# Four-layer transformer slice on eight cores: two MoE stages gated on the token side, the last six stages in one program, the output in four stores

**Trace summary.** One profiled execution on the slowest core, in us unless ns is written; L12 is line 12 of the kernel. 1 busy time (PEld: TensorE's weight loads), 2 busy tenths in 40 slices (PEclk: granted clock), 3 DMA queues, 4 the chain that ended last, 5 costly groups with the idle time before them and its releaser, 6 DMA issues. The chain is left out here.

```text
span 351.0 us, 4932 instructions; the slowest of 8 cores (346.3 to 351.0 us)
## 1 busy us (share of the span) xinstructions
PE 314.3 (90%) x1814; PEld 202.2 (58%) x1814; DVE 180.8 (52%) x603; ACT 153.3 (44%) x295; POOL 39.5 (11%) x58
## 2 busy tenths in 40 slices
PE   4999989999689998999886999889998998999991
PEld 3567988884267673322553678423257687787430
DVE  0077898155564584015254665501435998661454
ACT  1056577445063237653153655676324320445230
POOL 9103236210040000000000000000002000000041
PEclk9989999999989999999989999999998999999797
DMA  7996000000000000000000000000000000000001
GB/s 177 307 321 220 3 1 2 2 0 0 3 1 2 0 1 2 1 0 0 2 0 0 2 0 3 0 2 0 0 2 1 1 2 0 0 2 0 0 0 31
DMA packets 4874, 9.56 MB, mean 27 GB/s; under 512 B 1009, under 2 KB 3825, under 8 KB 4594
## 3 DMA queue, kind: packets, MB, share of 16 engines
q1 hardware_dynamic: 3490, 8.13, 7.4%
q10 hardware_dynamic: 1360, 1.11, 1.2%
HBM read 8.98 MB, written 0.26 MB: 26 GB/s over the span
## 5 line engine op out<-in xcount | busy, mean ns | idle before, releaser
L182 PE MATMUL banks<-zeros 128*128 128x256 f32 x372 | 95.9, 413 | 6.0 <-PEq L195 5.1
L182 PEld LDWEIGHTS banks<-zeros 128*128 128x128 f32 x372 | 74.0, 205 | 22.1 <-issue 8.3
L478 PE MATMUL banks<-moe_xt,img_moe 64*128 64x512 f32 x152 | 41.3, 635 | 3.4 <-ACT moe_hid L680 1.9
L680 ACT ACTIVATE moe_hid<-banks,img_moe 128x1024 f32<-128x1024 f32 x32 | 35.0, 1113 | 20.2 <-PE banks L478 19.6
L723 PE MATMUL banks<-moe_hid,img_moe 128*64 128x512 f32 x128 | 31.0, 605 | 0.0
L175 ACT ACT_TABLE_LOAD x17 | 21.8, 1283 | 15.2 <-PEq L195 15.0
L478 PEld LDWEIGHTS banks<-moe_xt,img_moe 64*128 64x128 f32 x152 | 11.8, 185 | 23.9 <-ACT moe_hid L680 16.7
L648 DVE SCALAR_TENSOR_TENSOR moe_wy<-banks,img_moe,moe_cwb 128x1024 f32<-128x1024 f32 x6 | 7.7, 1283 | 33.1 <-PE banks L723 33.1
L161 ACT ACTIVATE ve<-mv,eps 128x4 f32<-128x4 f32 x20 | 6.0, 298 | 39.1 <-DVE mv L140 39.1
L723 PEld LDWEIGHTS banks<-moe_hid,img_moe 128*64 128x64 f32 x128 | 7.8, 136 | 19.9 <-issue 18.2
L893 PE MATMUL banks<-img_moe,moe_hid 128*128 128x512 f32 x32 | 16.8, 680 | 0.0
(11 more groups left out here) (292 smaller groups left out, 497.2 us busy)
## 6 DMA issues: line engine op xcount, KB each, us to landing
img_moe<-image_moe SPq DMA_DIRECT2D x2, 1582.0 KB, 16.4
img_moe<-image_moe SPq DMA_DIRECT2D x1, 937.0 KB, 20.3
img_moe<-image_moe SPq DMA_DIRECT2D x1, 710.0 KB, 12.5
raw<-x ACTq DMA_DIRECT2D x2, 256.0 KB, 8.2
raw<-x SPq DMA_DIRECT2D x2, 256.0 KB, 8.9
img_attn<-image_attn SPq DMA_DIRECT2D x1, 451.0 KB, 18.6
img_attn<-image_attn SPq DMA_DIRECT2D x1, 434.0 KB, 11.7
img_attn<-image_attn SPq DMA_DIRECT2D x1, 385.0 KB, 11.8
```

The costliest lines, as they stand in the source:

```text
L182: nc.tensor.matmul(bank[:, 0:256], mem.zeros[:, 0:128], mem.zeros[:], start=True, stop=True)
L478: last = nc.tensor.matmul(banks[:, 512 * r:512 * r + 512], w1[rows_of(r), 128 * chunk:128 * chunk + 128], xt[rows_of(r), 0:512], start=Tru ...
L680: nc.scalar.activation(hid[:, n % RING], HB[n % 2][:], ACT.Relu if relu else ACT.Gelu, bias=b1[:, chunk:chunk + 1]).then_inc(S["hid_ready" ...
```

**Old kernel.**

| of the profiled execution | |
|---|---|
| its own time; span of the slowest core (core 5) | 352.83 us; 351.0 us |
| spans of the other seven cores | 346.3 to 347.9 us |
| mean granted TensorE clock, core 5; the others | 0.965; 0.973 to 0.984 |
| busy: TensorE, VectorE, ScalarE, GpSimd | 314.3 (90%), 180.8 (52%), 153.3 (44%), 39.5 us (11%) |
| matmuls on zeros (L182), within TensorE's busy time | 95.9 us |
| moe1, first hidden-layer matmul to last write of `h` | 131.68 to 174.14 us |
| one chunk of the hidden layer; one unit of the second layer, on TensorE | 1.13 us; 1.94 us |
| eight 128x128 transposes in a row (L1040, attn2) | 1.09 us |
| eviction of a 128x1024 chunk by ScalarE (L680) | 1.11 us |
| GpSimd sum of two 128x512 tiles (L1115) | 1.27 us |
| granted clock in 131.7:173.7, in 176:178 and in 266:268 | 1.00, 0.55, 0.50 |

**Task.**

```python
def _L1_ffn_ref(x, Wg, bg, W1, b1, W2, b2):      # moe1; moe2 is the same with gelu
    E, K, H = 8, 2, 256
    gate_scores = jnp.einsum('bsd,ed->bse', x, Wg) + bg
    topk_scores, topk_idx = jax.lax.top_k(gate_scores, K)
    topk_probs = jax.nn.softmax(topk_scores, axis=-1)
    combine = jnp.sum(topk_probs[..., None] * jax.nn.one_hot(topk_idx, E, dtype=x.dtype), axis=-2)
    out = jnp.zeros_like(x)
    for e in range(E):
        h = jax.nn.relu(jnp.einsum('bsd,hd->bsh', x, W1[e]) + b1[e])
        y = jnp.einsum('bsh,dh->bsd', h, W2[e]) + b2[e]
        out = out + combine[..., e:e + 1] * y
    return out

h = h + _L1_ffn_ref(_layernorm(h, axis=-1), ...)   # moe1
h = h + _L2_attn_ref(_layernorm(h, axis=-1), ...)  # attn2
h = h + _L2_ffn_ref(_layernorm(h, axis=-1), ...)   # moe2
h = h + _L3_attn_ref(_layernorm(h, axis=-1), ...)  # attn3
h = h + _L3_ffn_ref(_layernorm(h, axis=-1), ...)   # moe3, then the output is stored
```

**Change tried.** In `moe1` and `moe2` the gate is no longer turned or spread. ScalarE evicts each pair's outputs with the bias added (`keep_outputs`), TensorE transposes them to tokens on partitions (`turn_outputs`), VectorE multiplies them by the gate there (`weigh`), and GpSimd adds them to `h` for three of the four pairs; VectorE does so for the last. The second layer begins after four chunks of the hidden layer instead of eight. The six stages from `attn1` on form one program, whose tiles are carved out of two SBUF tensors (`Room`), one for attention and one for MoE; the barriers between the layers are gone, a stage waits for `kept` of the one before, and the waits for the weights are all in the first program. In `attn3` VectorE's memsets and constants come after the layer norm. `stage_out` is gone: the output is stored in four parts from within `moe3`, two of them after the first half of `h`. The numbers of filling matmuls change by one to four per stage. Lines taken out stand in the functions above; the diff shows mostly those put in.

```diff
+        for name in ("attn1", "moe1", "attn2", "moe2", "attn3", "moe3"):
+            sp.wait_ge(mem.loaded[name], 16)
...
-        step(nc.vector.tensor_tensor(cw[:], hot[:, 0], hot[:, 1], ALU.add))
+        ins = nc.vector.tensor_tensor(cw[:], hot[:, 0], hot[:, 1], ALU.add)
+        if whole:
+            ins.then_inc(S["weights_ready"], 1)
+            return
...
+    PAIRS, CHUNKS, UNITS, RING = E // 2, 2 * E, E, 6
+    LAST = PAIRS - 1
...
+    sb = mem.moe_room.clear()
...
+    ys = sb("ys", [128, 2, L])
+    prod = sb("prod", [128, 2, TT, 2, C])
...
+        "hidden", "hid_ready", "half_experts", "experts", "ys_ready", "y_turned", "weighed", "added", "summed", "kept"))
...
+    Y, YT = mem.pairs[2], mem.pairs[3]
     def chunk_of(n):
...
+    def cols(r):
+        return slice(512 * r, 512 * r + 512)
+    def tokens_of(p, part):
+        return prod[:, p % 2, :, part].rearrange("p (r k) c -> p r k c", r=2)
+    h_by_parity = mem.h[:, 0].rearrange("p (k r) c -> p r k c", r=2)
     def on_pool(pool):
...
+        for p in range(LAST):
+            pool.wait_ge(S["weighed"], p + 1)
+            for part in range(2):
+                if 2 * p + part:
+                    pool.wait_ge(S["added"], 2 * p + part)
+                nc.gpsimd.tensor_tensor(h_by_parity, h_by_parity, tokens_of(p, part), ALU.add).then_inc(S["added"], 1)
     def on_vector(dve):
...
+        gate_vector(nc, dve, mem, S, gate, mem.pairs[2].rearrange("p (r x) -> p r x", r=2)[:, :, 0:TT // 2 * E], w("br"),
+                    whole=True)
+        dve.wait_ge(S["weights_ready"], 1)
+        def weigh(p, tiles):
+            nc.vector.tensor_tensor(prod[:, p % 2, tiles], YT.rearrange("p (j e c) -> p j e c", e=2, c=C)[:, tiles],
+                                    gate.cw[:, tiles, 2 * p:2 * p + 2].unsqueeze(3).to_broadcast(
+                                        [128, tiles.stop - tiles.start, 2, C]), ALU.mult).then_inc(S["weighed"], 1)
+        for p in range(LAST):
+            dve.wait_ge(S["y_turned"], p + 1)
+            if p >= 2:
+                dve.wait_ge(S["added"], 2 * p - 2)
+            weigh(p, slice(0, TT))
+        dve.wait_ge(S["added"], 2 * LAST)
+        for r in range(2):
+            dve.wait_ge(S["y_turned"], LAST + 1 + r)
+            weigh(LAST, slice(4 * r, 4 * r + 4))
+            half = h_by_parity[:, r]
+            dve.wait_ge(S["weighed"], LAST + 1 + r)
+            nc.vector.tensor_tensor(half, half, tokens_of(LAST, 0)[:, r], ALU.add).then_inc(S["summed"], 1)
+            dve.wait_ge(S["summed"], r + 1)
+            nc.vector.tensor_tensor(half, half, tokens_of(LAST, 1)[:, r], ALU.add).then_inc(S["kept"], 1)
     def on_scalar(act):
...
         def evict(n):
...
+        def keep_outputs(p, at):
+            act.wait_ge(S["experts"], p + 1 + (at.start > 0))
+            nc.scalar.activation(ys[:, p % 2, at], Y[:, at], ACT.Identity, bias=b2[:, p:p + 1]).then_inc(S["ys_ready"], 1)
+        for n in range(3):
...
+        evict(3)
+        for u in range(1, UNITS):
+            for n in (2 * u + 2, 2 * u + 3):
+                if n < CHUNKS:
+                    evict(n)
+            if u % 2 and u < UNITS - 1:
+                p = u // 2
+                if p >= 2:
+                    act.wait_ge(S["y_turned"], p - 1)
+                keep_outputs(p, slice(0, L))
+        act.wait_ge(S["y_turned"], LAST - 1)
+        for r in range(2):
+            keep_outputs(LAST, cols(r))
     def on_tensor(pe):
...
+        fill(nc, mem, mem.bank[4], 19 if relu else 10)
...
+        def half_unit(u, r):
+            p, part = u // 2, u % 2
+            for e in range(2):
+                at = C * (4 * p + 2 * e + part)
+                last = nc.tensor.matmul(Y[C * e:C * e + C, cols(r)], w2[:, at:at + C], hid[:, (2 * u + e) % RING, cols(r)],
+                                        start=(part == 0), stop=(part == 1))
+            return last
         def unit(u):
...
+            if u == 0:
+                pe.wait_ge(S["gate"], 1)
+            elif u % 2 == 0:
+                pe.wait_ge(S["ys_ready"], u // 2)
...
+            half_unit(u, 0)
+            half_unit(u, 1).then_inc(S["experts" if u % 2 else "half_experts"], 1)
+        def turn_outputs(p, r):
...
+                at = 512 * r + 128 * k
+                last = nc.tensor.transpose(YT[:, at:at + 128], ys[:, p % 2, at:at + 128], mem.ident[:])
...
+        def turn(p):
+            pe.wait_ge(S["ys_ready"], p + 1)
+            if p:
+                pe.wait_ge(S["weighed"], p)
+            turn_outputs(p, 0)
+            turn_outputs(p, 1).then_inc(S["y_turned"], 1)
...
+        for n in range(1, 4):
...
+        unit(0)
+        for u in range(1, UNITS - 2):
+            hidden(2 * u + 2)
+            hidden(2 * u + 3)
+            unit(u)
+            if u % 2 == 0:
+                turn(u // 2 - 1)
+        first, second = UNITS - 2, UNITS - 1
+        hidden(CHUNKS - 2)
+        hidden(CHUNKS - 1)
+        pe.wait_ge(S["ys_ready"], LAST)
+        turn(LAST - 1)
+        pe.wait_ge(S["hid_ready"], CHUNKS)
+        half_unit(first, 0)
+        half_unit(second, 0).then_inc(S["experts"], 1)
+        half_unit(first, 1)
+        pe.wait_ge(S["ys_ready"], LAST + 1)
+        pe.wait_ge(S["weighed"], LAST)
+        turn_outputs(LAST, 0).then_inc(S["y_turned"], 1)
+        half_unit(second, 1).then_inc(S["experts"], 1)
+        pe.wait_ge(S["ys_ready"], LAST + 2)
+        turn_outputs(LAST, 1).then_inc(S["y_turned"], 1)
...
+    def store(queue, r, half):
+        rows = slice(64 * half, 64 * half + 64)
+        queue.dma_start(out[0].rearrange("(v k s r) c -> r s v k c", k=4, s=2, r=2)[r, half],
+                        of_parity(mem.h[rows, 0], r)).then_inc(mem.stored, 16)
+    def on_sync(sp):
+        sp.wait_ge(S["kept"], 1)
+        for half in range(2):
+            store(sp, 0, half)
+        sp.wait_ge(S["kept"], 2)
+        store(sp, 1, 0)
+        sp.wait_ge(mem.stored, 64)
...
+        act.wait_ge(S["kept"], 2)
+        store(act, 1, 1)
...
-        fill(nc, mem, mem.bank[7], 12)
+        fill(nc, mem, mem.bank[7], 11)
...
-        fill(nc, mem, PT[0], 7)
+        fill(nc, mem, TQ[0], 11)
...
+        normalise(nc, dve, mem, lambda r: of_parity(mem.h[:, 0], r), lambda r: of_parity(z, r), 0, S,
+                  input_ready(dve, before), part=of_parity)
...
-                fill(nc, mem, UP[3], 10)
+                fill(nc, mem, K, 11)
...
+            mem.open.extend(mem.loaded.values())
...
+        with ExitStack() as group:
+            mem.attn_room = Room(nc, group, "attn_room", ATTN_ROOM)
+            mem.moe_room = Room(nc, group, "moe_room", MOE_ROOM)
+            attn1 = stage_attn1(nc, mem, group, "attn1", None)
+            moe1 = stage_moe_wide(nc, mem, group, "moe1", attn1)
+            attn2 = stage_attn2(nc, mem, group, "attn2", moe1)
+            moe2 = stage_moe_wide(nc, mem, group, "moe2", attn2)
+            attn3 = stage_attn3(nc, mem, group, "attn3", moe2)
+            moe3 = stage_moe3(nc, mem, group, "moe3", attn3, out)
+            stages = (attn1, moe1, attn2, moe2, attn3, moe3)
+            with nc.Block() as block:
+                @block.sync
+                def _(sp):
+                    moe3.sync(sp)
```

More of the change, by code:

```diff
@@ L1 @@
+import math
 import numpy as np
@@ L43 @@
 ATT_EPS = 1e-6
+ATTN_ROOM, MOE_ROOM = 15000, 11600
 IMAGES = {
@@ L102, in sb, with __init__, clear, take @@
         return self.ctx.enter_context(self.nc.sbuf_tensor(name, shape, dt))
+class Room:
+    def __init__(self, nc, ctx, name, size):
+        self.size, self.at = size, 0
+        self.all = ctx.enter_context(nc.sbuf_tensor(name, [128, size], F32))
+    def clear(self):
+        self.at = 0
+        return self.take
+    def take(self, name, shape, dt=F32):
+        rows, *dims = shape
+        n = math.prod(dims)
+        part = self.all[0:rows, self.at:self.at + n]
+        self.at += n
+        assert self.at <= self.size, name
+        if dt is not F32:
+            part = part.bitcast(dt)
+        letters = "abcd"[:len(dims)]
+        if len(dims) > 1:
+            part = part.rearrange(f"p ({' '.join(letters)}) -> p {' '.join(letters)}", **dict(zip(letters, dims)))
+        return part
 def per_tile(stat, width=C):
@@ L394, in __init__, with gate_vector @@
         self.parts = sb("cw_parts", [128, TT, 2, E], FR) if top2 else None
-def gate_vector(nc, dve, mem, S, gate, scores, bias):
+def gate_vector(nc, dve, mem, S, gate, scores, bias, whole=False):
     lg, m8, i8, dif, ex, wtop, hot, cw = gate.lg, gate.m8, gate.i8, gate.dif, gate.ex, gate.wtop, gate.hot, gate.cw
@@ L437, in gate_vector @@
         own()
-        step(nc.vector.tensor_tensor(cw[:], hot[:, 0], hot[:, 1], ALU.add))
+        ins = nc.vector.tensor_tensor(cw[:], hot[:, 0], hot[:, 1], ALU.add)
+        if whole:
+            ins.then_inc(S["weights_ready"], 1)
+            return
+        step(ins)
         own()
@@ L642, in on_vector @@
         pairs_vector(nc, dve, S, T, xt)
```

(93 more changed lines are left out.)

53 lines of the change are left out of this document (2 added, 51 removed).

**After the run.** Run time went down by 3.4%.

The kernel after took 341.3 us (median of 10 runs, 339.2 to 346.4) where the kernel before took 353.95 us in the same series (351.12 to 354.79): a ratio of 0.9657, 95% interval 0.9615 to 0.9699, that is 12.1 us less. Predicted were 344.0 us from 353.05, or 9.0 us less. In some executions one die runs at a lower clock and takes longer; the ratio and the experiments leave them out, the medians (12.65 us apart) are of all ten runs, and of the kernel with the barriers put back, which had no others, only the cores 2 to 7 are used.

What follows compares the result with a forecast made beforehand. The prediction took TensorE to set the time in the wide MoE stages. Savings of 3.6 (MoEs), 1.1 and 2.8 (boundaries) and 1.5 (end) summed to 9.0 us, so 344.0 us, range 340.0 to 348.0 us.

Steps and rivals of the forecast that it cites:

- The MoE stages: moe1 and moe2: TensorE ends some 3.5 us earlier, the tail gives part back, leaving 1.8 us saved per MoE, 3.6 for both.
- The tail: End of each wide MoE: h final about 2.1 us after the last matmul with waits, instead of 0.45 us.
- The additions by GpSimd: In the wide MoE stages: at 1.27 us each they keep up, except that the third pair's delay the tail slightly.
- The boundary from moe1 to attn2: Between moe1 and attn2: VectorE's 1.1 us standing at the barrier goes.
- The boundary from moe2 to attn3: Between moe2 and attn3: without barrier, with constants moved and fills at full clock, norm and transposes begin about 2.8 us earlier.
- The fills at half clock: Without barriers, eleven fills at 0.85 us delay transposes 4 us at both boundaries; about 356 us; over 1% slower: chance 0.02.
- The end: Output stores: half the output gone earlier, the rest on two queues without a barrier, saves about 1.5 us.

**Why the prediction was right in direction and range, and too small.**

The time fell by 12.1 us (ratio 0.9657; medians of ten runs 353.95 and 341.3 us), and 9.0 were predicted. **The main cause is the shorter work of the two wide MoE stages**, 7.3 of the 10.65 us by which the span fell on the mean of the eight cores (the mean core below): from its first norm to its last write of `h` moe2 took 44.05 us on most cores instead of 47.99, and moe1 44.05 instead of 47.56. With these two stages alone put into the kernel before, they were as short, and the time was 346.7 us against 354.5. Of those 7.8 us only part is the stages' own: the mean core gained 4.0 us there, as the barriers that were left cost the stages behind more.

- **The MoE stages, predicted 1.8 us each, measured 3.5 (moe1 with attn1) and 3.8 (moe2): mis-sized.** The prediction took 9 us away (turning and spreading the gate, two gathers, one wait), added 4.4 us (four turns), and wrote 3.5 for what its own terms make 4.6, without giving a reason for the difference. On core 1 TensorE took 42.01 us from the first chunk to its last matmul of moe2 before (218.64 to 260.65) and 37.30 us after (214.71 to 252.01): 4.7 us less. The tail was overpriced too: last matmul to final `h` went from 0.46 to 1.65 us, not to 2.1. The additions by GpSimd held up only the first half of the last pair, by about 0.15 us, and not the end. And one fill (a matmul on zeros) less ahead of moe2 gave 0.41 us, which the prediction passed over; with the old numbers of fills moe2 took 44.46 us instead of 44.05. 4.7 - 1.2 + 0.4 is 3.9 us, and without the fill, as in moe1, 3.5.
- **What the prediction did not see within the stage: new waits, and a lower price of the chunks that stay.** From start to start on core 1, what went took 8.5 us in moe2 and the four turns 4.4. TensorE waited 1.2 us for evictions near the end (0.39 and 0.79 us), for which the prediction has no term. Against that, the twelve chunks behind the first four took 11.5 us instead of 13.3: four of them had been held up by their evictions, at 1.2 us each, and eight had stood alone at 1.06 us, where a chunk in a pair takes 0.96. 8.5 - 4.4 - 1.2 + 1.8 is 4.7 us. That the prediction's terms make 4.6 is therefore in part luck. How much the order matters was shown by issuing the same matmuls as chunk, half unit, chunk, half unit: moe2 then took 46.31 us instead of 44.05.
- **The boundary from moe1 to attn2, predicted 1.1 us: right** (1.12 to 0.04 us on every core). attn2 behind it gave another 0.44 us on the mean core.
- **The boundary from moe2 to attn3, predicted 2.8 us: too much.** It was read on the slowest core of one execution, where ten fills took 6.24 us at half clock and held back the transposes by 1.3 us. On the seven other cores the same fills took 4.55 us, and on core 1 they held back nothing. On the mean core the boundary itself gave 1.64 us, and attn3 behind it gave back 0.24.
- **The fills at half clock, feared as the way to a slower kernel, did not come, and for the reason given: they begin right behind the last transposes.** The granted clock was 1.00 in 170:176 and in 254:262 on all eight cores after. With the barriers put back into the new kernel, TensorE idled 2.74 us behind moe1, its clock went to 0.50 on five of the cores 2 to 7, eleven fills took 6.67 us on most of these, and attn2 and attn3 grew from 39.5 to 41.9 and from 46.2 to 49.2 us on its cores 2 to 7. So a barrier with its clearing of semaphores costs the new kernel, with its numbers of fills, not 1 us but about 3.5 (6.9 for two), and putting the MoE stages in alone lost some 3 us of their 7.4 in the stages behind them. With seven fills instead of eleven in attn2, and no barrier, the clock fell there on all eight cores, and attn2 took 41.7 us.
- **The end, predicted 1.5 us: right** (1.69; last `h` to end of span 4.48 to 2.79). With two late stores on one queue it was 3.45: 1.03 us was the barrier, 0.66 us the four-part store.
- **Not predicted: a loss of about 0.6 us at the barrier that stayed.** From the norm of moe0 to that of attn1 the kernel before took 23.80 us, the kernel after 24.37 on seven of eight cores. TensorE idled there 2.65 us instead of 2.07, and its clock fell behind it: in 97:104 it was 0.76 to 0.84 on all eight cores, where before it was 1.00 in 96.5:104 on five of the eight. Clearing 9 instead of 12 of the semaphores of the loads changed nothing (24.37), so the cause is open.

The stretches add up to 10.65 us on the mean core and 10.8 on the slowest one of the profiled executions (352.83 to 342.0 us). Against the 9.0 predicted, the MoE stages gave 3.7 us more, the boundary to attn3 1.2 less, and the first barrier and the other stretches together 0.9 less, so that the total came out closer than its parts. The 1.5 us between 10.65 and the 12.1 of the ratio were not traced to a stage; the time of one kernel varies by more than that from run to run (339.2 to 346.4 us after).

**What to carry to other kernels.**

Sum the operations that a change removes and adds, say what a discount is for, and ask of the operations that stay whether their price changes: here new waits took 1.2 us per MoE and cheaper chunks gave 1.8, and neither was in the sum. Read what waits and clocks cost from all cores, not from the slowest one. A barrier can cost more than the time that an engine stands at it, here about 3.5 us instead of 1.1, when TensorE's clock falls behind it; when work is shortened ahead of a barrier, look how long TensorE idles at it, and when the barrier goes, set the number of fills anew.

**What the runs showed that was not expected.**

- Stages are repeatable to 0.02 us across cores and executions as long as the clock is full: moe2 took 44.04 to 44.07 us on 38 of the 40 cores of the kernels that share it, and 44.6 on the other two, at a granted clock of 0.99. Differences between cores come in steps with the clock, as in moe3, 30.8, 32.3 or 34.0 us at a granted clock of 0.98 to 0.99, 0.94 to 0.95 and 0.90.
- The fall of the clock can come late. With seven fills ahead of attn2 TensorE idled 2.20 us before the transposes; on core 0 the clock was still 1.00 up to 184 us and 0.56 to 0.59 in 184:192, 9 us behind the idle stretch, while on four other cores it was 0.50 to 0.72 already in 176:180.
- The same idleness does not always bring the clock down: after 2.74 us at the barrier put back behind moe1 it fell on five of six cores, and after 1.46 us at the last barrier of the kernel before on one of eight.
- A fill beyond need can cost its whole length, 0.41 us in moe2 on all eight cores, or nothing, as in moe1.
